# Which tokens of a group share a partition: tokens 2p and 2p+1 in place of p and p+128

## The edit

Partition p now holds tokens 2p (tile 0) and 2p+1 (tile 1) of a group; tile 2 stays. Columns of feature-major tensors are taken with a step of two for tiles 0 and 1, as the loaded operand or, in the transposes, as the PSUM output. Both tokens of a partition are neighbours in the output, so that the store of 256 tokens writes 1024 contiguous bytes from each partition. Nothing else differs.

```diff
+TOKENS = (slice(0, 256, 2), slice(1, 256, 2), slice(T - 128, T))
...
-            eng.dma_start(out[n * T:n * T + 256, :].rearrange("(j p) d -> p j d", p=128),
+            eng.dma_start(out[n * T:n * T + 256, :].rearrange("(p j) d -> p j d", p=128),
                           rows_of[:, 0:2, :]).then_inc(out_done, 16)
...
-                    for j, t0 in enumerate(TILE):
-                        last = nc.tensor.transpose(tr_ps[:, t0:t0 + 128], yn[g.par][:, j, :], ident)
+                    for j, tokens in enumerate(TOKENS):
+                        last = nc.tensor.transpose(tr_ps[:, tokens], yn[g.par][:, j, :], ident)
...
-                    for j, t0 in enumerate(TILE):
-                        last = mm(ps[:, j * D:(j + 1) * D], xT[g.par][:, t0:t0 + 128], wtok[:, :],
+                    for j, tokens in enumerate(TOKENS):
+                        last = mm(ps[:, j * D:(j + 1) * D], xT[g.par][:, tokens], wtok[:, :],
...
-                    for j, t0 in enumerate(TILE):
-                        last = nc.tensor.transpose(tr_ps[:, t0:t0 + 128], xn[g.par][:, j, :], ident)
+                    for j, tokens in enumerate(TOKENS):
+                        last = nc.tensor.transpose(tr_ps[:, tokens], xn[g.par][:, j, :], ident)
...
-                        for j, t0 in enumerate(TILE):
-                            last = mm(so_ps[:, j * D:(j + 1) * D], prod[g.par][:, c, t0:t0 + 128], wo[:, c, :],
+                        for j, tokens in enumerate(TOKENS):
+                            last = mm(so_ps[:, j * D:(j + 1) * D], prod[g.par][:, c, tokens], wo[:, c, :],
...
-                for j, t0 in enumerate(TILE):
-                    last = mm(ffn_ps[n][:, j * D:(j + 1) * D], yq[q][:, g * T + t0:g * T + t0 + 128],
+                for j, tokens in enumerate(TOKENS):
+                    last = mm(ffn_ps[n][:, j * D:(j + 1) * D], yq[q][:, g * T:g * T + T][:, tokens],
```

## The computation

```python
h = patches @ W + b                                  # per token, 128 features
h = h + attn(layernorm(h))                           # attn: below
h = h + ffn(layernorm(h))

xn   = x / max(norm(x) * H ** -0.5, EPS) * ln_g      # attn, per token
act  = silu(xn @ uv_w.T + uv_b);  u, v, base = split(act)
q, k = rope(base * gamma + beta)
kern = square(relu((q @ k.T + w_bias[idx]) / sqrt(S)))   # within one sequence
attn = (u * (kern @ v)) @ o_w.T + o_b + x

x_scale = 448 / max(abs(x));  w_scale = 448 / max(abs(weight))   # ffn: maximum over all tokens
ffn = (fp8(x * x_scale) @ fp8(weight.T * w_scale)) / x_scale / w_scale
```

## The kernel as it stood

| | |
|---|---|
| time, median of 3 | 111.27 us (111.21 to 111.58) |
| the profiled execution | 111.51 us, span 109.6 us |
| busy share | TensorE 90%, its loads 79%, VectorE 72%, ScalarE 60%, GpSimd 42% |
| chain that ended last | PE 77%, DVE 11%, ACT 4%, issue 4% |
| DMA | 5.26 MB in 6620 packets, HBM written 1.51 MB |
| 98 to 110 us | last matmul group at 103.63 us, last two stores issued at 105.86 and 105.87 us |

### Profiler output for the unedited kernel

How to read it: one execution, slowest core, us unless ns; L and a number is a source line. 1 busy time by engine, 2 the same in 40 slices (tenths; PEclk the granted TensorE clock), 3 DMA queues, 4 the chain that set the end, 5 groups by cost and what they waited for, 6 DMA issues and landing times.

```text
span 109.6 us, 2075 instructions
## 1 busy us (share of the span) xinstructions
PE 98.5 (90%) x689; PEld 87.0 (79%) x689; DVE 78.7 (72%) x287; ACT 66.0 (60%) x154; POOL 46.2 (42%) x60
## 2 busy tenths in 40 slices
PE   5996699799999999999999999999999995699840
PEld 2382398699999999999999999999999962469830
DVE  3159648866894995997699499397974984799920
ACT  3121778593894788598399479968734143513610
POOL 1456434707069447926916954753361330000000
PEclk9999999999999999999999999999999999655996
DMA  2950004041031005005003001200000000001585
GB/s 84 255 127 32 0 12 125 9 96 41 0 81 57 6 22 118 0 0 138 6 3 69 0 0 29 49 0 0 0 0 0 6 0 0 0 3 48 144 232 127
DMA packets 6620, 5.26 MB, mean 48 GB/s; under 512 B 977, under 2 KB 6482, under 8 KB 6610
## 3 DMA queue, kind: packets, MB, share of 16 engines
q1 hardware_dynamic: 6096, 4.93, 17.6%
q10 hardware_dynamic: 418, 0.20, 0.7%
q0 software_dynamic: 96, 0.00, 0.1%
HBM read 2.30 MB, written 1.51 MB: 35 GB/s over the span
## 4 chain that ended last, share of the span: by engine, by line
PE 77%; DVE 11%; ACT 4%; issue 4%; DVEq 0%
PE bank L447 13%; PE bank L473 10%; PE bank L308 7%; PE bank L310 7%; PE bank L309 7%; PE bank L399 5%; PE bank L345 5%; DVE summed L974 4%; PE bank L368 4%; PE bank L415 3%; PE bank L322 3%; PE bank L432 3%; PE bank L362 2%; DVE coarse L968 2%; PE bank L499 1%
## 5 line engine op out<-in xcount | busy, mean ns | idle before, releaser
L650 POOL TENSOR_TENSOR pcos<-base,con 128x368 f32<-128x368 f32 x8 | 7.8, 975 | 19.6 <-ACT base L517 19.6
L447 PE MATMUL bank<-kern,vv 92*128 92x92 f32 x128 | 15.4, 274 | 0.0
L775 DVE SCALAR_TENSOR_TENSOR prod<-bank,uT 128x368 f32<-128x368 f32 x16 | 8.5, 536 | 9.2 <-PE bank L447 9.2
L447 PEld LDWEIGHTS bank<-kern,vv 92*128 92x128 f32 x128 | 14.9, 192 | 0.2 <-issue 0.2
L517 ACT ACTIVATE uT<-bank,col 128x368 f32<-128x368 f32 x16 | 8.3, 563 | 9.5 <-PE bank L310 9.4
L563 ACT ACTIVATE xn<-bank,nmrx,rxg 128x128 f32<-128x128 f32 x24 | 9.2, 458 | 5.2 <-DVE nmrx L855 5.2
L473 PE MATMUL bank<-wo,prod 128*128 128x128 f32 x96 | 12.0, 274 | 0.0
L473 PEld LDWEIGHTS bank<-wo,prod 128*128 128x128 f32 x96 | 11.8, 191 | 0.0
L659 POOL TENSOR_TENSOR psin<-bswp,con 128x368 f32<-128x368 f32 x8 | 7.8, 970 | 7.9 <-DMA bswp<-base 7.9
L668 POOL TENSOR_TENSOR rr<-powin,expo 128x3 f32<-128x3 f32 x8 | 7.2, 904 | 8.9 <-DVE powin L820 6.4
L688 POOL TENSOR_TENSOR rr<-powin,expo 128x6 f32<-128x6 f32 x7 | 10.2, 1459 | 1.8 <-DVE powin L882 1.8
(11 more groups left out here) (124 smaller groups left out, 244.3 us busy)
## 6 DMA issues: line engine op xcount, KB each, us to landing
xT<-patches SPq DMA_DIRECT2D x8, 184.0 KB, 2.6
bswp<-base SPq DMA_DIRECT2D x14, 92.0 KB, 2.1
out<-h SPq DMA_DIRECT2D x7, 128.0 KB, 1.8
out<-h SPq DMA_DIRECT2D x2, 224.0 KB, 2.7
wuv<-uv_t SPq DMA_DIRECT2D x1, 320.0 KB, 4.1
con<-consts SPq DMA_DIRECT2D x1, 156.0 KB, 4.1
wo<-o_t SPq DMA_DIRECT2D x1, 128.0 KB, 3.2
out<-h ACTq DMA_DIRECT2D x1, 128.0 KB, 3.3
```

The source lines that it names most:

```text
L447: last = mm(per_batch(kv_ps[c], b), vv[g.par][:, b, c * 128:(c + 1) * 128], per_batch(kern[g.par], b), start=True, stop=True)
L775: v.scalar_tensor_tensor(prod[g.par][:, c, :], kv_ps[c][:, 0:T], 1.0 / D, uT[g.par][:, c, :], ALU.mult, ALU.mult).then_inc(prod_ready, 1)
```

## On the chip

The kernel needs nearly the same time, 0.27% more.

The changed kernel takes 111.57 us (median of 20 runs, 111.30 to 111.97), the kernel before 111.25 us (20 runs, 111.14 to 111.64). The ratio is 1.0027, interval 1.0018 to 1.0037: slower, by 0.3 us.

The account below looks back on a forecast made before the run. The prediction took TensorE's chain of waits to bound the kernel up to about 91 us, then VectorE's scaling, then the final stores. With stepped accesses free, 111.27 - 0.05 gave about 111.2 us, range 110.6 to 112.3.

Parts of the forecast that it names:

- I expect neither to slow: On TensorE's path: 96 stepped matmul loads over eight groups and at most 32 of 48 stepped transposes would cost nothing extra.
- slack behind VectorE: Last stage: its matmuls with stepped loads were said to have slack behind VectorE, so they were left out of the 96.
- The load sets the pace: TensorE matmuls with 128 loaded columns: time goes by loaded, not moving, columns, at 0.86 ns a column.
- Stepped transposes: Transposes writing every second PSUM element, 0.11 us each, at most 32 of 48 on the path: expected not to slow.
- transposes at double time: Rival on TensorE's path: stepped transposes alone add 32 times 0.11 us, 3.5 us, so 114.8 us; chance 0.1.
- Stepped loads at double time: Rival on TensorE's path: stepped loads take twice the time, 96 times 0.11 us, 10.6 us, about 122 us; chance 0.1.
- The store's gain: Final stores: 128 KB leave in 128 packets, not 256; cost is per byte, even 10 ns fixed would give 0.08 us.

## Looking back

### Why the prediction was wrong

**What it said.** 111.2 us, 110.6 to 112.3, most likely no change. 111.57 us is within the range, but the change is a small, clear loss, forecast with a chance of 0.28.

**The main cause.** A TensorE load that takes every second f32 column costs 5 to 6 ns more than the contiguous one, about 5% of its 110 to 112 ns, and in this kernel those loads stand on a chain of waits that runs through TensorE almost without a break from 20 to 91 us. With the step in the loads alone the kernel took 111.73 us against 111.31: 0.42 us, more than the 0.32 that the whole change lost. From the first product of the values to the last copy of results it took 81.00 us, with the whole change 81.00, before 80.58. The twelve matmuls of a group's attention output went from 1.34 to 1.38 us, eight times, and those of the last layer's final group from 1.62 to 1.67.

**The step that failed** is "I expect neither to slow", said of the stepped loads and of the transposes that write with a step. It was right of the transposes and wrong of the loads, whose cost the sum put at nothing. Its ground was that a stepped load covers addresses no faster than a matmul that streams 368 contiguous columns in 0.17 us. Worked out, that comparison says the opposite. The stream covers 1472 bytes of a partition in 170 ns, 8.7 bytes per ns; a stepped load at 0.86 ns a column would have to cover 8 bytes in that time, 9.3 bytes per ns. At 8.7 its 1024 bytes take 118 ns, 6 to 8 ns above the contiguous load. With a step of two in the sixteen loads of the values a load took 116 ns (1.86 us for sixteen), 8.8 bytes per ns. So the forecast's own comparison gave 7% more, and was read as "no faster"; on a chain that waits for that very operation 5% was the main cost. That a rate of addresses is what holds the load is argued from this agreement, not shown; nor does a run show that such a rate holds the stream.

A second term was wrong in a small way: the loads of the last stage were said to have slack behind VectorE. Its last group has none, and 0.05 us of the loss arose there.

**The load sets the pace: right.** The forecast read this from matmuls whose time went by the loaded columns, not by the streamed ones. The values' product streams only 92 columns, and yet it grew from 1.76 to 1.86 us when only its loads got a step of two.

**Stepped transposes: right.** With the step in the transposes alone the ratio was 0.9997 (0.9987 to 1.0007), and three took 0.33 us as before. The rival, transposes at double time and 114.8 us, did not occur. It was named with the rule of the Trainium skill (SBUF — State Buffer, Door 1: The DMA port swizzle, the note on cachelines) that a non-contiguous PSUM access slows matmuls significantly. For f32 transposes that write every second element at 0.86 ns a column, the measurement goes against that rule. Faster matmuls, such as the stream of 368 columns at 0.46 ns each, were not run with a stepped output.

**Stepped loads at double time: wrong at this step, right at the next.** That rival, 122 us, would have needed 110 ns more per load, not 5. With a step of four, 16 bytes, in the loads of the values it came true: 231 ns a load, and the kernel took 130.02 us against 111.29.

**The store's gain: right.** Forecast 0.05 us, with packets that cost by the byte. With the new store alone the kernel took 111.22 us against 111.31, ratio 0.9990 (0.9980 to 0.9999): 0.09 us, at the edge of what these runs resolve. The last 128 KB kept the DMA engines busy for the same share of a window of equal length in 144 packets as in 272.

So a gain of 0.1 us at the end was bought with 0.4 us on the chain.

### What to carry to other kernels

Where the chain of waits (the work that ended last, followed back through what each step waited for) runs through TensorE, and matmuls keep pace with their loads, a load's access pattern is on the path: a step of two in f32 cost 5% of a load here, a step of four doubled it. Before a layout is changed for the DMA's sake, price both sides in the same unit: 64 loads at 5 ns in the attention output alone, 0.32 us, outweighed the 0.09 us that half the packets of every large store gave back. An argument of the kind "no faster than something that already runs" has to be worked out to the per cent when it concerns the operation that sets the pace.

### What the runs showed of the hardware that was not expected

Loads of 128 f32 columns, by step: 110 ns contiguous (512 bytes of a partition from first to last), 116 ns with a step of two (1024 bytes), 231 ns with a step of four (2048 bytes). Two and four fit one rate, 8.8 and 8.9 bytes of address per ns; the contiguous load, at 4.7, is held by something else. So a load behaves as the longer of 0.86 ns a column and its address span at about 8.8 bytes per ns. That is a reading that fits the measured points; no run varied the alignment or the type, so that it is argued, not shown.

The Trainium skill (SBUF — State Buffer, Door 1: The DMA port swizzle, the note on cachelines) has 16-byte lines of which each must be hit twice for full speed. The runs agree in the main: two hits per line cost 5%, which the rule gives as free, and one hit doubles the load. A count of such lines fits the stepped loads as well as the address span does: 64 lines in 116 ns, 128 in 231. A step of eight, which would tell the two apart, was not run.

Slow loads may also cost clock. With the step of four in the values' loads the granted clock averaged 0.62 of 2.4 GHz, in part the lower level of 1.2 GHz, behind two of the eight slow products of the profiled execution. TensorE was busy throughout these stretches by the profile, and the twelve contiguous matmuls in them took 1.79 and 1.83 us, not 1.34. In the profiles of the other kernels the clock is 1.00 from 24 to 87 us. Why it fell behind these two products and not behind the other six stays open.
